# A rotary projection's bias addition moved from VectorE to ScalarE, and its last addition to GpSimd

**Profile.** How to read it: one execution, slowest core, us unless ns; L and a number is a source line. 1 busy time by engine, 2 the same in 40 slices (tenths; PEclk the granted TensorE clock), 3 DMA queues, 4 the chain that set the end, 5 groups by cost and what they waited for, 6 DMA issues and landing times. The chain is left out here.

```text
span 2329.4 us, 40893 instructions
## 1 busy us (share of the span) xinstructions
PE 2118.6 (91%) x13314; PEld 1818.2 (78%) x13314; DVE 1637.8 (70%) x3088; ACT 1364.2 (59%) x2735; POOL 885.1 (38%) x821
## 2 busy tenths in 40 slices
PE   8999979999999999999999989996699898898891
PEld 6888768988889888998889878884577677777770
DVE  5899957876787767876778755665476676676662
ACT  3677756665776656765666642232466565566561
POOL 1000023332333323333233313777465656665651
PEclk9999989999999999999999999997799899999995
DMA  7555572011411033110610017662698888898976
GB/s 240 190 212 216 211 252 82 24 60 68 160 65 60 19 126 129 43 60 32 224 69 28 19 67 277 209 238 76 195 243 226 220 226 221 229 235 228 227 182 175
DMA packets 137588, 352.98 MB, mean 152 GB/s; under 512 B 17472, under 2 KB 35008, under 8 KB 132800
## 3 DMA queue, kind: packets, MB, share of 16 engines
q1 hardware_dynamic: 104640, 283.43, 35.2%
q0 software_dynamic: 32768, 67.26, 13.8%
HBM read 219.42 MB, written 131.33 MB: 151 GB/s over the span
## 5 line engine op out<-in xcount | busy, mean ns | idle before, releaser
L601 PE MATMUL p_S<-p_kT,p_q 128*128 128x512 f32 (+3 forms) x1920 | 474.8, 377 | 25.8 <-DMA p_q<-qk_scratch 20.0
L601 PEld LDWEIGHTS p_S<-p_kT,p_q 128*128 128x128 f32 x1920 | 324.6, 190 | 75.1 <-issue 21.1
L793 POOL TENSOR_SCALAR p_prob<-p_prob,p_inv 128x128 f32<-128x128 f32 (+7 forms) x256 | 191.4, 748 | 468.8 <-DVE p_inv L741 468.8
L793 POOL TENSOR_SCALAR p_prob<-p_prob,p_inv,p_part 128x1024 f32<-128x1024 f32 x128 | 153.1, 1196 | 496.1 <-DVE p_inv L746 496.1
L1480 POOL DMA_INDIRECT sum_scratch<-p_y,p_tokT x128 | 228.0, 1782 | 215.4 <-DMA sum_scratch<-p_y,p_tokT 165.2
L613 PE MATMUL p_TP<-p_ident,p_prob 128*128 128x128 f32 x2176 | 304.2, 274 | 1.8 <-DVE p_pT1l L752 1.8
L730 DVE TENSOR_REDUCE p_nmax<-p_S 128x1 f32<-128x1024 f32 (+7 forms) x256 | 252.0, 984 | 23.0 <-PE p_S L601 22.0
L613 PEld LDWEIGHTS p_TP<-p_ident,p_prob 128*128 128x128 f32 x2176 | 246.2, 141 | 25.9 <-DVE p_pT1l L752 5.6
L688 ACT CAST p_pT0h<-p_TP 128x512 fp32r<-128x512 f32 (+3 forms) x320 | 155.2, 527 | 152.0 <-PE p_TP L613 150.7
L688 ACT CAST p_pT1h<-p_TP 128x512 fp32r<-128x512 f32 (+3 forms) x320 | 154.7, 526 | 152.8 <-PE p_TP L613 152.5
L632 PE MATMUL p_O<-p_pT0h,p_v 128*128 128x256 f32 x1088 | 227.4, 293 | 6.0 <-DVE p_pT0l L752 6.0
(11 more groups left out here) (213 smaller groups left out, 4584.4 us busy)
## 6 DMA issues: line engine op xcount, KB each, us to landing
p_w_raw<-in_gu SPq DMA_DIRECT2D x64, 768.0 KB, 5.1
qk_scratch<-p_qout SPq DMA_DIRECT2D x80, 512.0 KB, 2.6
o_scratch<-p_oT SPq DMA_DIRECT2D x128, 256.0 KB, 2.1
p_ot<-o_scratch SPq DMA_DIRECT2D x32, 1024.0 KB, 7.3
p_q<-qk_scratch SPq DMA_DIRECT2D x15, 2048.0 KB, 9.1
p_w_raw<-in_gu SPq DMA_DIRECT2D x64, 256.0 KB, 5.1
v_scratch<-p_vout SPq DMA_DIRECT2D x16, 512.0 KB, 3.2
p_t_raw<-in_dn SPq DMA_DIRECT2D x32, 256.0 KB, 6.5
```

The lines of the kernel that those rows point to most:

```text
L601: mm = nc.tensor.matmul(out, x, y, start=(n == 0), stop=(n == 2))
L793: nc.gpsimd.tensor_scalar(prob[k][:, cols], prob[k][:, cols], inv[:, k:k + 1], scale, ALU.mult, ALU.mult).then_inc(normed, 1)
```

**Timings so far.**

| | before |
|---|---|
| median of three runs | 2336.1 us (2331.59 to 2341.56) |
| profiled execution, its own time | 2331.59 us |
| its span in the trace | 2329.4 us |
| mean granted TensorE clock | 0.957 of full speed |
| busy over the span: PE, DVE, ACT, POOL | 91%, 70%, 59%, 38% |

**Reference program.**

```python
q = (x @ Wq + bq).reshape(B, T, H, HD)
k = (x @ Wk + bk).reshape(B, T, HKV, HD)
v = (x @ Wv + bv).reshape(B, T, HKV, HD)
...
return jnp.stack([a * c - b * s, a * s + b * c], axis=-1).reshape(x.shape)   # _rope
...
q = _rope(q, cos, sin)
k = _rope(k, cos, sin)
```

**Patch.** ScalarE evicts every tile once more, unswapped and with the bias, into a new SBUF tile `qb`, ahead of the two half-height evictions. VectorE multiplies `qb` by the cosine in place of reading PSUM and adding the bias itself, and no longer keeps its own copy of the bias. The sum of the two products moves from VectorE to GpSimd. TensorE may overwrite a PSUM buffer when ScalarE has evicted it, and no longer waits for VectorE's products. VectorE takes each tile's products only when GpSimd has summed those of two tiles before, whose buffers they reuse, and GpSimd writes `qr` only when VectorE has finished with its last contents.

```diff
-        bias_v = [sb(f"bias_v{k}", [P, 1]) for k in range(2)]
+        qb = [sb(f"qb{k}", [P, 512]) for k in range(2)]
...
-                            pe.wait_ge(q_prod, n * NT + t - NT + 1)
+                            pe.wait_ge(q_swap, n * NT + t - NT + 1)
...
+                nc.scalar.activation(qb[t % 2][:], pq[t][:], ACT.Identity, bias=bias[k][:])
                 nc.scalar.activation(sw[t % 2][0:half, :], pq[t][half:P, :], ACT.Identity, bias=bias[k][half:P])
                 nc.scalar.activation(sw[t % 2][half:P, :], pq[t][0:half, :], ACT.Identity, bias=bias[k][0:half]
                                      ).then_inc(q_swap, 1)
...
             def weights_lo(n, k):
                 dve.wait_ge(w_hi, n + 1)
-                nc.vector.tensor_copy(bias_v[k][:], w_raw[k][:, NC * P:])
...
-            def rotate(q, n, head, t, first):
-
+            def q_products(q, t, early):
+
+                dve.wait_ge(q_swap, q + 1)
+                if not early:
+                    dve.wait_ge(q_rot, q - 1)
                 k, cols = t % 2, slice(t * 512, (t + 1) * 512)
-                if t == 0:
-                    dve.wait_ge(w_lo, n + 1)
-                dve.wait_ge(q_swap, q + 1)
-                nc.vector.scalar_tensor_tensor(rc[k][:], pq[t][:], bias_v[head][:], cosT[:, cols], ALU.add, ALU.mult)
+                nc.vector.tensor_tensor(rc[k][:], qb[k][:], cosT[:, cols], ALU.mult)
                 nc.vector.tensor_tensor(rs[k][:], sw[k][:], sinT[:, cols], ALU.mult).then_inc(q_prod, 1)
-
-            def join(q, t, first):
-
-                k = t % 2
-                if not first:
-                    dve.wait_ge(q_hi, q - (NT - 1))
-                wait_alone(dve, passed, q_prod, q + 1)
-                nc.vector.tensor_tensor(qr[t][:], rc[k][:], rs[k][:], ALU.add).then_inc(q_rot, 1)
...
-                        rotate(n * NT + t, n, k, t, first and k == 0)
+                        q_products(n * NT + t, t, first and k == 0 and t < 2)
...
-                        join(n * NT + t, t, first and k == 0)
...
+            def sum_products(i, first):
+                for k in range(2):
+                    for t in range(NT):
+                        q = i * (2 * NT) + (k * NT + t)
+                        pool.wait_ge(q_prod, q + 1)
+                        if not (first and k == 0):
+                            pool.wait_ge(q_lo, q - (NT - 1))
+                        nc.gpsimd.tensor_tensor(qr[t][:], rc[t % 2][:], rs[t % 2][:], ALU.add).then_inc(q_rot, 1)
+
+            loop(pool, NH // 2, sum_products)
```

**Effect.** Slower: a run takes 1.0% more time than it did.

The changed kernel takes 2361.18 us in the median of four runs (2358.37 to 2365.24), against 2338.83 us for the kernel before in the same comparison (2331.59 to 2342.74). The ratio is 1.0101, with a 95% interval of 1.0078 to 1.0125: about 22 to 24 us slower. The forecast was 2349 us, with a range of 2340 to 2356 us.

The account below looks back on a forecast made before the run. ScalarE was to become the bound: twenty heads at 11.62 us take 232.4 us, less 0.7 us, so 231.7 us, 12.7 us over 219 us. 2336.1 + 12.7 gives 2348.8, rounded to 2349 us; range 2340 to 2356 us.

Parts of the forecast that it names:

- the direction: Whole kernel: slower, chance 0.60; within half a per cent 0.37; faster 0.03.
- TensorE bounds the heads before the change: Rotated projections: TensorE sets the pace, busy for all 219.00 us of 219 us, 2.74 us per tile.
- GpSimd's addition would stay hidden: Heads: GpSimd's addition takes 1.386 us, under 2.9 us per tile, its result needed two tiles later; adds nothing.
- far from full: Heads: VectorE, busy 209.21 us of 219 before, loses one 512-wide addition and the bias copy.
- ScalarE's extra pass would cost 12.7 us: Heads: one more ScalarE pass per tile makes ScalarE the bound, 231.7 us in place of 219 us.
- 11.62 us per head: ScalarE's time for four tiles: 12 x 0.70 + 3 x 0.65 + 0.53 + 0.09 + 0.65, 2.9 us per tile.
- a distance of 0.65 us: ScalarE in the heads: an eviction starts 0.65 us after a 512-wide cast.
- the way to end not slower: Heads: full-height pass overlaps its neighbours, adding only about 0.55 us; ScalarE needs 2.75 us per tile, time 2338 us.
- an engine that would grow past TensorE: Heads: ScalarE becomes the bound, 2.9 us per tile against 2.74 us of TensorE.

**Why the prediction was wrong: the direction held, the price and the cause did not.**

**What happened.** The change made the kernel 1.0101 times as long (1.0078 to 1.0125): 2361.18 us against 2338.83 us, where 12.7 us more than 2336.1 us had been forecast. Of the 12 us between the forecast and the measured time 2.7 us are the kernel before, which took longer in the comparison. The cause of the slowdown is GpSimd's addition of the two products. A VectorE instruction that reads two tiles of SBUF and starts while the addition runs is held until the addition ends. One VectorE instruction in each tile of 512 tokens is stretched from 0.68 to 1.78 us, VectorE then needs 12.22 us for a head of four tiles, and TensorE, which needs 10.95 us in the kernel before, waits for it. From the first to the last of the 80 tiles it takes 238.0 us in place of 217.0 us, and the next stage starts 23.6 us later. The Trainium skill, in "SBUF — State Buffer", section "Who interferes with whom", states this rule: a VectorE instruction with two SBUF inputs contends with a GpSimd instruction that reads SBUF, and whoever comes second is blocked fully; a VectorE instruction with at most one SBUF input, outside the two-port modes, doesn't contend. The traces agree: 1.78 us beside GpSimd with both inputs in SBUF, ending 0.54 to 0.56 us after the addition, which is most of the instruction's own 0.68 us, and 0.74 us with one input in PSUM. With an addition half as wide the held instruction takes 1.23 us.

**That TensorE bounds the heads before the change** was right: 219.00 us busy in 219 us.

**That GpSimd's addition would stay hidden, and so add nothing,** was the step that failed. It was priced by its own duration, 1.386 us against 2.9 us per tile, and by when its result is needed. Both hold up: after the change an addition takes 1.65 us, and ScalarE hardly waits for it. What was left out is what it does to its neighbour. VectorE was called far from full once the addition was gone. It loses four 0.60 us instructions and a copy of the bias in each head and is charged four holds of 1.10 us, so it ends up full: 180.00 us busy in 180 us.

**That ScalarE's extra pass would cost 12.7 us** failed too. With only the pass, and the sum on VectorE, the kernel took 1.0027 times the time before (1.0011 to 1.0042), and the tiles ran for 220.3 us, as they did in the kernel before with nothing changed but the place of its weight tiles. With the change less the pass, it took 1.0082 (1.0053 to 1.011), and the tiles ran for 237.3 us, nearly all of the loss. The sum charged ScalarE 11.62 us per head, with a distance of 0.65 us from a cast to the eviction behind it. That distance was read ahead of a half-height eviction. In the run with only the pass, the full-height pass started 0.53 us after the cast of a tile and 0.52 us after the cast of the weights, so a head costs ScalarE about 4 x (0.53 + 0.69 + 0.70 + 0.70) + 0.09 + 0.52 = 11.1 us, 2.77 us per tile, close to the 2.75 us that the forecast named as the way to end not slower. TensorE needs 2.79 us per tile in that kernel (220.3 us for 79) and just hides it. With the weight tiles at their old place TensorE needs 2.75 us (217.0 us for 79), and the pass would then cost some 2 us in all: an estimate from these distances, which no run shows.

**Why the forecast still had the direction.** That was luck. It named an engine that would grow past TensorE, and one did, but another one. Its 12.7 us and the measured 22 to 24 us aren't one term mis-sized; the term that it had is close to nil, and the term that it lacked is nearly all of the loss.

**The two parts belong together.** The addition costs the heads nothing when VectorE's first product reads PSUM: with only the addition moved, VectorE is busy for 158.44 us of 180 and the tiles run for 220.3 us, as with the weight tiles moved and nothing else. The pass makes that product read SBUF as well, so that all of VectorE's work in a tile can be held. In the whole time the kernel with only the addition moved is at 1.0049 (1.0026 to 1.0071), more than the 3.3 us of its heads explain. In its profiled execution 7 us more lie in the attention stage, whose code is the same, and what causes them wasn't found.

**A loss that hides behind the bound.** The change also moves the weight tiles by 64 bytes. In the kernel before with only that move, 776 matmuls ran in 180 us where 788 had, and the tiles took 220.3 us and not 217.0 us. In the change it costs nothing: with the old placement restored the tiles still ran for 238.0 us.

**What to carry to other kernels.**

Work given to GpSimd isn't priced by its own duration alone: list what VectorE does in the meantime, count which of those instructions read two SBUF tiles, and add to VectorE's time the part of GpSimd's duration that falls on them (here 1.10 us of 1.65 us per tile). An eviction that turns a PSUM input into an SBUF input can take away the one instruction that could run beside GpSimd. When a pass is added to a nearly full engine, take the distance between starts for the very pair of instructions that will follow each other, and compare the sums of all engines and not only the one that got more work.

**What the runs showed that was not expected.**

- A held VectorE instruction isn't shown as idle time. Its duration contains the hold (1.78 us for 0.68 us of work). The busy share thus reads 100% of an engine that works for about two thirds of the time: 12.22 us per head, of which 4.4 us are holds.
- GpSimd seems to be held too. Its addition takes 1.65 us in the heads, where it starts beside a VectorE instruction with two SBUF inputs, and one of the same shape 1.32 us in the median in a later stage of the kernel before. This rests on the durations alone; no run was made for it.
- The pace of f32r matmuls depended on where the stationary tiles lie in SBUF: 0.2284 us each (788 in 180 us) with the weights where the kernel before has them, 0.2320 us (776 in 180 us) with them 64 bytes earlier in each partition, same instructions and same granted clock of 1.00. Why it does so was not tried.
